# Expert phases with chunks of 8, 24, 24 and 8 token tiles, combination inside the tile loop, and two biases added by VectorE

**Profile.** How to read it: one execution, slowest core, us unless ns; L and a number is a source line. 1 busy time by engine, 2 the same in 40 slices (tenths; PEclk the granted TensorE clock), 3 DMA queues, 4 the chain that set the end, 5 groups by cost and what they waited for, 6 DMA issues and landing times.

```text
span 11469.4 us, 92890 instructions
## 1 busy us (share of the span) xinstructions
PE 8526.6 (74%) x24491; PEld 4076.8 (36%) x24491; DVE 9504.8 (83%) x9883; ACT 7190.6 (63%) x8772; POOL 6366.0 (56%) x3262
## 2 busy tenths in 40 slices
PE   4533567857888777778877888787877778777696
PEld 3322355523333333333333333333333333333464
DVE  7766763369999999999999999999999999999533
ACT  1222222367777777777777777777777777777332
POOL 0000005256676767677667676776766776677452
PEclk7666668989889999999998998999999889999798
DMA  3000002157777777777777777877777777887322
GB/s 89 0 0 0 0 0 73 53 192 266 268 265 263 269 265 270 268 262 269 258 269 268 260 268 263 272 263 261 268 263 265 269 261 262 267 270 271 112 81 60
DMA packets 810511, 2323.40 MB, mean 203 GB/s; under 512 B 117897, under 2 KB 261914, under 8 KB 810058
## 3 DMA queue, kind: packets, MB, share of 16 engines
q1 hardware_dynamic: 793674, 2284.55, 59.2%
q0 software_dynamic: 16384, 33.59, 1.0%
HBM read 2253.57 MB, written 64.23 MB: 202 GB/s over the span
## 4 chain that ended last, share of the span: by engine, by line
DVE 45%; PE 35%; issue 9%; ACT 7%; POOL 3%; DVEq 1%; SPq 0%; DMA 0%; POOLq 0%; ACTq 0%
DVE arena L1952 18%; DVE psum L1942 11%; PE psum L1614 10%; PE psum L1537 6%; PE psum L1112 3%; PE psum L1612 3%; PE psum L1090 2%; ACT psum L1740 2%; DVE arena L1881 1%; ACT L1733 1%; ACT xn L1718 1%; DVE arena L1928 1%; DVE arena L1934 1%; PE psum L1099 1%; DVE stats L1913 1%
## 5 line engine op out<-in xcount | busy, mean ns | idle before, releaser
L1825 POOL TENSOR_TENSOR arena<-arena 128x1024 f32<-128x1024 f32 x2048 | 5061.4, 2474 | 2341.9 <-DVE arena L1952 1872.1
L1614 PE MATMUL psum<-arena,ident 128*128 128x512 f32 x8192 | 4444.4, 668 | 1227.1 <-POOL arena L1825 1220.4
L1952 DVE TENSOR_TENSOR_SCAN arena<-arena,psum 128x1024 f32<-128x1024 f32 x2048 | 4681.4, 2286 | 261.3 <-DVE psum L1942 7.3
L1740 ACT ACTIVATE psum<-arena 128x1024 f32<-128x1024 f32 x2048 | 2091.7, 1022 | 1331.7 <-DVE arena L1952 1329.2
L1614 PEld LDWEIGHTS psum<-arena,ident 128*128 128x128 f32 x8192 | 1586.3, 207 | 3749.2 <-POOL arena L1825 2174.6
L1942 DVE TENSOR_TENSOR psum<-arena,psum 128x1024 f32<-128x1024 f32 x2048 | 2483.1, 1212 | 171.7 <-ACT psum L1740 171.2
L1733 ACT ACTIVATE arena<-arena,m_col 128x1024 f32<-128x1024 f32 x2048 | 2326.3, 1139 | 4.5 <-POOL arena L1851 2.2
L1537 PE MATMUL psum<-arena 128*128 128x512 f32 x2048 | 967.4, 595 | 68.6 <-ACT arena L1661 68.6
L851 POOL MEMSET arena<- 128x8 f32 x2 | 0.2, 104 | 1625.1 <-DVEq L345 1615.5
L1612 PE MATMUL psum<-arena 128*128 128x512 f32 x512 | 395.7, 866 | 363.9 <-DVE arena L1881 358.8
L886 POOL DMA_INDIRECT arena<-expert_rows,arena x256 | 242.8, 948 | 606.8 <-DVE x L1014 358.0
(11 more groups left out here) (243 smaller groups left out, 9818.3 us busy)
## 6 DMA issues: line engine op xcount, KB each, us to landing
arena<-bc_rows SPq DMA_DIRECT2D x4096, 512.0 KB, 5.1
arena<-tap_rows SPq DMA_DIRECT2D x64, 512.0 KB, 5.3
arena<-sorted_rows SPq DMA_DIRECT2D x104, 192.0 KB, 2.7
expert_rows<-arena SPq DMA_DIRECT2D x104, 192.0 KB
sorted_rows<-zero_row SPq DMA_DIRECT2D x4, 2496.0 KB, 20.2
bc_rows<-arena SPq DMA_DIRECT2D x64, 128.0 KB, 1.9
arena<-in_L_attn_fw_in_W_dram SPq DMA_DIRECT2D x36, 128.0 KB, 6.0
arena<-in_L_attn_bw_in_W_dram SPq DMA_DIRECT2D x36, 128.0 KB, 5.8
```

What stands on the lines that cost most here:

```text
L1614: last = nc.tensor.matmul(y_bank[:, cols[g]], ident[:, :], prod[:, q % BUFS, cols[g]], start=False, stop=(s == STATE - 1))
L1740: act.activation(slot_bank[q % 2], b_all[:, q % B_BUFS, :], ACT.Copy).then_inc(b_copied, 1)
L1825: pool.tensor_tensor(prod[:, q % BUFS, :], state[:, q % BUFS, :], c_all[:, q % C_BUFS, :], ALU.mult).then_inc(multiplied, 1)
L1952: nc.vector.tensor_tensor_scan(state[:, q % BUFS, along], decay[:, along], driven[:, along], 0.0, ALU.mult, ALU.add).then_inc(scanned, 1)
```

**Old kernel.**

| what | value |
|---|---|
| median of three runs | 11466.44 us (11465.18 to 11470.92) |
| profiled execution, its own time | 11471.17 us |
| span of its trace | 11469.4 us, 92890 instructions |
| busy: PE, DVE, ACT, POOL | 8526.6 (74%), 9504.8 (83%), 7190.6 (63%), 6366.0 (56%) us |
| clock granted to TensorE, mean | 0.867 of full speed |
| fetches (line 886), both phases | x256, 242.8 us busy, 606.8 us idle before them |

**Task.**

```python
x = x + 0.5 * _L1_ffn_ref(_layernorm(x, axis=-1), gate_w, gate_b, w1, b1, w2, b2)
...
gate_logits = jnp.einsum('bsd,de->bse', x, gate_w) + gate_b
weights = jax.nn.softmax(gate_logits, axis=-1)
top_w, top_idx = jax.lax.top_k(weights, K)          # K = 2 of E = 8 experts
top_w = top_w / jnp.sum(top_w, axis=-1, keepdims=True)
out = jnp.zeros_like(x)
for e in range(E):
    w_e = jnp.sum(jnp.where(top_idx == e, top_w, 0.0), axis=-1)
    h = jax.nn.gelu(jnp.einsum('bsd,dh->bsh', x, w1[e]) + b1[e], approximate=False)
    y = jnp.einsum('bsh,hd->bsd', h, w2[e]) + b2[e]
    out = out + w_e[..., None] * y
```

**Patch.** The chunks become 8, 24, 24 and 8 token tiles (23, 55, 55 and 23 slot tiles, again 156), with a shorter last group in a chunk, 54 groups in place of 52. Twelve of the sixteen combinations move into the tile loop, behind fixed tiles. The gate's bias is added by one VectorE operation over all logits in place of a one-row matmul for each token tile; the second bias is added by VectorE as it empties the result bank, from rows spread over all partitions, in place of a one-row matmul for each slot tile. Table operations are split by chunk.

```diff
-        CHUNKS = 4
         TOKEN_TILES = B * TILES
-        CHUNK_TOKENS = TOKEN_TILES // CHUNKS
+        CHUNK_TOKENS = (8, 24, 24, 8)
+        CHUNKS = len(CHUNK_TOKENS)
+        CHUNK_SLOTS = [(2 * n * P + EXPERTS * (P - 1)) // P for n in CHUNK_TOKENS]
+        TOKEN_AT = [sum(CHUNK_TOKENS[:c]) for c in range(CHUNKS)]
+        SLOT_AT = [sum(CHUNK_SLOTS[:c]) for c in range(CHUNKS)]
+        SLOT_TILES = sum(CHUNK_SLOTS)
         GROUP = 3
-        CHUNK_GROUPS = 13
-        CHUNK_SLOTS = GROUP * CHUNK_GROUPS
-        assert 2 * CHUNK_TOKENS * P + EXPERTS * (P - 1) < (CHUNK_SLOTS + 1) * P
-        GROUPS = CHUNKS * CHUNK_GROUPS
-        SLOT_TILES = CHUNKS * CHUNK_SLOTS
+        slot_groups = [(c, at, min(GROUP, CHUNK_SLOTS[c] - at)) for c in range(CHUNKS) for at in range(0, CHUNK_SLOTS[c], GROUP)]
+        GROUPS = len(slot_groups)
+        assert GROUPS % 2 == 0 and sum(CHUNK_TOKENS) == TOKEN_TILES
+        group_of = [(g, k) for g, (c, at, n) in enumerate(slot_groups) for k in range(n)]
+        chunk_of = [c for c in range(CHUNKS) for t in range(CHUNK_TOKENS[c])]
+        last_group = [max(g for g, one in enumerate(slot_groups) if one[0] == c) for c in range(CHUNKS)]
+        combine_at = {84: 0, 88: 1, 92: 2, 96: 3, 100: 4, 104: 5, 108: 6, 112: 7, 142: 8, 146: 9, 150: 10, 154: 11}
...
-        gate_b = sb("gate_b", [1, EXPERTS])
+        gate_b = sb("gate_b", [P, EXPERTS])
...
-        b2_row = scratch([1, EXPERTS * HID])
+        b2_rows = scratch([P, EXPERTS * HID])
...
+        def by_run(tile, c):
+
+            at, n = EXPERTS * TOKEN_AT[c], CHUNK_TOKENS[c]
+            return tile[:, at:at + EXPERTS * n].rearrange("p (e t) -> p e t", e=EXPERTS)
+
+        def by_tile(tile, c):
+
+            at, n = EXPERTS * TOKEN_AT[c], CHUNK_TOKENS[c]
+            return tile[:, at:at + EXPERTS * n].rearrange("p (t e) -> p e t", e=EXPERTS)
...
-            sp.dma_start(b2_row[:, :].rearrange("o (e h) -> o e h", e=EXPERTS)[:, :, 0:C],
-                         a["L1_ffn_b2"].rearrange("(o e) c -> o e c", o=1)).then_inc(b2_loaded, 16)
+            sp.dma_start(b2_rows[:, :].rearrange("p (e h) -> p e h", e=EXPERTS)[:, :, 0:C],
+                         a["L1_ffn_b2"].rearrange("(o e) c -> o e c", o=1).to_broadcast([P, EXPERTS, C])).then_inc(b2_loaded, 16)
...
-                if t % CHUNK_TOKENS == 0:
-                    last = (t // CHUNK_TOKENS + 1) * CHUNK_GROUPS - 1
+                if t in TOKEN_AT:
+                    last = last_group[chunk_of[t]]
                     for g in (last - 1, last):
                         pool.wait_ge(y_stored[g % 2], 16 * (call * GROUPS // 2 + g // 2 + 1))
...
-            link(nc.vector.tensor_reduce(r_max[:, :], logits, AX_X, ALU.max))
-            nc.vector.tensor_tensor(prob[:, :, :], logits, over(r_max[:, :], EXPERTS), ALU.subtract).then_inc(shifted_ready, 1)
+            link(nc.vector.tensor_tensor(prob[:, :, :], logits, gate_b[:, :].unsqueeze(1).to_broadcast([P, TOKEN_TILES, EXPERTS]), ALU.add))
+            link(nc.vector.tensor_reduce(r_max[:, :], prob[:, :, :], AX_X, ALU.max))
+            nc.vector.tensor_tensor(prob[:, :, :], prob[:, :, :], over(r_max[:, :], EXPERTS), ALU.subtract).then_inc(shifted_ready, 1)
...
-            per_chunk = dict(c=CHUNKS, e=EXPERTS)
-            link(nc.vector.tensor_copy(counts[:, :, :].rearrange("p (c e) t -> p c e t", **per_chunk),
-                                       bank[1][:, :].rearrange("p (c t e) -> p c e t", **per_chunk)))
-            link(nc.vector.tensor_tensor_scan(sofar[:, :, :].rearrange("p s t -> p (s t)"), restart[:, :],
-                                              counts[:, :, :].rearrange("p s t -> p (s t)"), 0.0, ALU.mult, ALU.add))
-            link(nc.vector.tensor_scalar(tiles_int[:, :].bitcast(I32), sofar[:, :, CHUNK_TOKENS - 1], float(P - 1), None, ALU.add))
+            for c in range(CHUNKS):
+                step = nc.vector.tensor_copy(by_run(counts, c), by_tile(bank[1], c))
+            link(step)
+            link(nc.vector.tensor_tensor_scan(sofar[:, :], restart[:, :], counts[:, :], 0.0, ALU.mult, ALU.add))
...
-                nc.vector.tensor_copy(y_out[:, g % 2, :], bank[6 + g % 2][:, 0:GW]).then_inc(y_ready, 1)
-
-            for g in range(2):
-                turned_rows(g)
-            for t in range(UP_LEAD):
-                add_bias(t)
-            for t in range(SLOT_TILES):
-                g, k = divmod(t, GROUP)
-                if k == 1 and g + 2 < GROUPS:
-                    turned_rows(g + 2)
-                if t + UP_LEAD < SLOT_TILES:
-                    add_bias(t + UP_LEAD)
-                if k == 1 and g >= 1:
-                    expert_out(g - 1)
-            expert_out(GROUPS - 1)
-
-            for n in range(FETCHES):
+                first = SLOT_AT[slot_groups[g][0]] + slot_groups[g][1]
+                for k in range(slot_groups[g][2]):
+                    step = nc.vector.tensor_tensor(y_out[:, g % 2, k * C:(k + 1) * C], bank[6 + g % 2][:, k * C:(k + 1) * C],
+                                                   b2_rows[:, bass.ds(expert.pop(first + k), C)], ALU.add)
+                step.then_inc(y_ready, 1)
+
+            def combine(n):
...
                 dve.wait_ge(fetched[n % FETCH_RING], 16 * FETCH * (2 * call + n // FETCH_RING + 1))
...
+            for g in range(2):
+                turned_rows(g)
+            for t in range(UP_LEAD):
+                add_bias(t)
+            for t in range(SLOT_TILES):
+                g, k = group_of[t]
+                if k == 0 and g + 2 < GROUPS:
+                    turned_rows(g + 2)
+                if t + UP_LEAD < SLOT_TILES:
+                    add_bias(t + UP_LEAD)
+                if k == 0 and g >= 1:
+                    expert_out(g - 1)
+                if t in combine_at:
+                    combine(combine_at[t])
+            expert_out(GROUPS - 1)
+            for n in range(len(combine_at), FETCHES):
+                combine(n)
...
-                    nc.tensor.matmul(logits, xnT[:, j // 4, (j % 4) * P:(j % 4 + 1) * P], gate_w[:, :], start=True, stop=False)
-                    last = nc.tensor.matmul(logits, ones[0:1, :], gate_b[:, :], start=False, stop=True)
+                    last = nc.tensor.matmul(logits, xnT[:, j // 4, (j % 4) * P:(j % 4 + 1) * P], gate_w[:, :], start=True, stop=True)
...
-                nc.tensor.matmul(into, ones[0:1, :], b2_row[:, bass.ds(at, C)], start=True, stop=False)
                 pe.wait_ge(hT_ready, tiles_done + t + 1)
                 for c in range(HCH):
                     last = nc.tensor.matmul(into, hidden_T[:, t % 2, c * P:(c + 1) * P], w2[:, bass.ds(at + c * C, C)],
-                                            start=False, stop=(c == HCH - 1))
-                if k == GROUP - 1:
+                                            start=(c == 0), stop=(c == HCH - 1))
```

More of the change, by code:

```diff
@@ L709, in macaron_kernel @@
         slot_of = scratch([P, TOKEN_TILES, EXPERTS])
-        counts = scratch([P, CHUNKS * EXPERTS, CHUNK_TOKENS])
-        sofar = scratch([P, CHUNKS * EXPERTS, CHUNK_TOKENS])
+        counts = scratch([P, CHOICES])
+        sofar = scratch([P, CHOICES])
         r_max = scratch([P, TOKEN_TILES])
@@ L722, in macaron_kernel @@
         first_slot = scratch([P, CHUNKS * EXPERTS])
-        steps_row = scratch([1, CHUNK_SLOTS])
+        steps_row = scratch([1, max(CHUNK_SLOTS)])
         past = scratch([1, SLOT_TILES, EXPERTS - 1])
@@ L732, in macaron_kernel @@
         assert arena_used[0] <= ARENA - 2 * EXPERTS * HID
-        sorted_rows = [nc.dram_tensor(f"sorted_rows{c}", (CHUNK_SLOTS * P, C), F32, kind="Internal").ap() for c in range(CHUNKS)]
-        expert_rows = [nc.dram_tensor(f"expert_rows{c}", (CHUNK_SLOTS * P, C), F32, kind="Internal").ap() for c in range(CHUNKS)]
+        sorted_rows = [nc.dram_tensor(f"sorted_rows{c}", (CHUNK_SLOTS[c] * P, C), F32, kind="Internal").ap() for c in range(CHUNKS)]
+        expert_rows = [nc.dram_tensor(f"expert_rows{c}", (CHUNK_SLOTS[c] * P, C), F32, kind="Internal").ap() for c in range(CHUNKS)]
         moe_weights_loaded = sem("moe_weights_loaded")
@@ L779, in moe_weights_sync @@
             sp.dma_start(gate_w[:, :], a["L1_ffn_gate_w"]).then_inc(moe_weights_loaded, 16)
-            sp.dma_start(gate_b[:, :], a["L1_ffn_gate_b"].rearrange("(o e) -> o e", o=1)).then_inc(moe_weights_loaded, 16)
+            sp.dma_start(gate_b[:, :], a["L1_ffn_gate_b"].rearrange("(o e) -> o e", o=1).to_broadcast([P, EXPERTS])).then_inc(moe_weights_loaded, 16)
             sp.dma_start(b1[:, :, :], a["L1_ffn_b1"]).then_inc(moe_weights_loaded, 16)
@@ L799, in moe_weights_pool @@
                                pattern=[[1, P]], channel_multiplier=-1).then_inc(moe_const, 1)
-            pool.memset(restart[:, :].rearrange("p (s t) -> p s t", t=CHUNK_TOKENS)[:, :, 0:1], 0.0).then_inc(moe_const, 1)
+            for c in range(CHUNKS):
+                pool.memset(by_run(restart, c)[:, :, 0:1], 0.0).then_inc(moe_const, 1)
```

(78 more changed lines are left out.)

**Forecast.** TensorE was taken to bound the expert phases' tile loop. Savings of 65 + 30 + 10 + 50 = 155 us for each phase, 310 us for both, gave 11160 us from 11466.44, 8 times in 10 between 11110 and 11230.

**Effect.** Change in run time: -3.1%.

The changed kernel takes 11107.11 us (median of three runs, 11106.25 to 11108.79) against 11466.44 us: a ratio of 0.9686, 95% interval 0.9664 to 0.9708. It is 359 us faster, 49 us more than the 310 us forecast, and the time lies 3 us under the range.

A forecast was written before the change was run, and what follows sets the result against it.

The forecast's parts named there:

- What sets the pace of the loop: Expert phase's tile loop: TensorE sets the pace at 2.80 us per slot tile; VectorE adds the bias in time spent waiting.
- The price of a one-row matmul: Tile loop: removing the second-bias matmul saves 0.42 us for each of 156 tiles, 65 us for each phase.
- The gate's stage: Gate: removing bias matmuls saves about 32 us a phase, less 2 to 3 us for split table operations and added VectorE operation.
- The loop's start: Before the first rows: 16 scatters for 32 start the loop 20 us sooner; waiting for the second chunk costs 10 us.
- The loop's end: After the tile loop: twelve combinations inside it free buffers for fetches, leaving some 32 us of tail, 50 us less.
- The way to a slower kernel: Tile loop: combinations waiting for late fetches delay TensorE some 14 us at each of 24 places, about 11500 us; slower 0.02.

**Why the prediction was right in direction and too small.**

The main cause of the gain is that the one-row bias matmuls are gone, and the largest part of it is the second bias. Putting that bias back as a one-row matmul, with all else as changed, cost 142.9 of the 359 us (11249.96 us against 11107.11). Putting the gate's one-row matmuls back cost 76.8 us (11183.86). The combinations moved back behind the loop cost 106.9 us (11213.98), and even chunks cost 26.8 us (11133.94). That the four add up to 353 us is partly luck, as each also holds a share of the spread of the scan phase between the expert phases. In the second phase alone they cost 70.1, 38.1, 49.6 and 14.1 us, together 171.9 of 187.8 us. The parts overlap: with the second bias put back, the slower loop hardly waits for the second chunk and leaves a shorter tail, so that 95 us of matmuls show as 70.

Point by point:

- **What sets the pace of the loop: right.** The prediction said that TensorE does and that VectorE has room for the bias. Without the matmul a slot tile went from 2.80 to 2.19 us, and VectorE took the bias over in time that it had spent waiting: its idle time ahead of the first bias fell from 215.8 to 131.1 us in the second phase, and did not vanish.
- **The price of a one-row matmul: the step that failed.** The prediction took the distance from the bias matmul's start to the next matmul's start, 0.42 us for each tile, 65 us for each phase. The runs show 0.61 us, 95 us for each phase. The other 0.19 us lie in the neighbours: turning the hidden rows ahead of it took 0.53 us and takes 0.43, the down matmuls behind it took 0.99 and take 0.90. With the bias put back alone all three returned to the old values. Part of this stood in the trace of the kernel before: at the start of its loop, where no bias matmul follows, turning the hidden rows took 0.44 us (10914.31 to 10914.75), and where one follows 0.53 (10915.61 to 10916.14).
- **Why it costs that much: the one row, not the further matmul.** A bias matmul over 128 rows with the same 128 columns took 0.22 us and left its neighbours at 0.43 and 0.90 us; the kernel took 11160.24 us with it and 11249.96 us with the one-row form. With 128 rows the weight loads of the bias and of the down matmuls start 0.11 and 0.10 us ahead of their matmuls; with one row both start only together with them. So on both sides of the one-row matmul the weights are no longer loaded ahead. The Trainium skill, TensorEngine Tiling (Array Packing), Key Properties, says that a change of the tiling mode drains TensorE. If one row among 128 is such a change, which no row here shows, the late weight loads and the 0.39 us agree with it; why the loads come late stays open.
- **The gate's stage: right in kind, too small by the same step.** The prediction counted the 31.8 us of the bias matmuls' weight loads, 30 us after the added VectorE work. Measured are 38.4 us in the traces. A token tile there took 1.05 us for two matmuls of 0.52 us and takes 0.43 us for one, so the removed one-row matmul again had also slowed the one beside it. A batch of eight token tiles took 10.17 us and takes 5.21, for eight batches 39.7 us, of which the added VectorE work leaves 38.4. The stage runs at a granted clock of 0.50 (1.2 of 2.4 GHz) before and after.
- **The loop's start: right, and its price too low.** The prediction let the loop start 20 us sooner and then wait about 10 us for the second chunk. The first up matmul came 20.3 us sooner after the first scatter. The wait for the second chunk's rows was 12.0 us, and the clock granted after it, 0.50 for 6 us, cost 2.8 us more: the first four steps behind it (up, turn, down, up) took 5.82 us, and the same four take 3.05 us later in the loop. With even chunks that wait is gone and the loop is 15.0 us shorter. So of the 20.0 us that the uneven chunks gain at the start and the 9.2 us at the end, 14 us are left for each phase.
- **The loop's end: right in size and cause, with some luck in the parts.** The tail fell from 87.2 to 37.2 us, 50.0 against 50 forecast. With all combinations after the loop it was 86.8 us again, so what frees it is that combinations return buffers to the fetches early. But the third chunk's fetches began at 11006.55 us, 46.5 us before the loop's end and not 57; the eight batches then ran without a break and issued their last fetch 32 us behind the loop's end, as forecast. The prediction also read the line at 11366.6 us as the first combination; it is that combination's second half, and the first half starts at 11365.5 us, which changes little.
- **The way to a slower kernel did not occur.** It was that combinations wait for late fetches inside the loop and hold up TensorE. A combination took VectorE 2.36 us inside the loop, and TensorE kept its 2.19 us for each tile. VectorE waited for fetched rows only in the four combinations behind the loop (4.75, 7.71, 7.64 and 7.81 us).

The account of the second phase's loop closes to about 1 us: 156 x 0.61 = 95.2 us saved, less 12.0 us of wait and 2.8 us of low clock, gives 80.4 us; the traces show 79.2. The forecast for the same stretch was 55 us. The 24 us there and the 8 us in the gate's stage are nearly all of the 33 us for each phase by which it was short. The scan phase, which the forecast held constant, was 13 us longer in the one profiled execution of the changed kernel; with its code untouched it lay between 8408.7 and 8430.0 us in the experiments, so nothing shows that the change made it longer.

**What to carry to other kernels.**

Price a matmul that is to be removed by the distance between the same points of two rounds with and without it, not from its own start to the next start: a one-row matmul between 128-row ones took 0.61 us of TensorE here, where a 128-row matmul with as many columns took 0.22 us. Where VectorE has slack, it can add a bias as it empties the bank; where it has none, a case that was not run here, a bias spread over 128 rows with weights of 1/128 is the cheaper matmul: the kernel took 11160.24 us with it, 11249.96 us with the one-row form and 11107.11 us with VectorE. When late gathers share a ring of buffers, consume them inside the main loop, and cut the last chunk small, but look at what the second chunk then waits for.

**What the runs showed of the hardware that was not expected.**

- A one-row matmul slows the 128-row matmuls on both of its sides, by about 0.10 us ahead of it and 0.09 us behind it at full clock. Its own weight load and the one behind it start no sooner than their matmuls, where the weight loads of the 128-row matmuls started about 0.1 us ahead of theirs without it.
- In the gate's stage TensorE was granted 0.50 of its clock (1.2 GHz) over 36 us before (10790 to 10826 us) and 18 us after (10600 to 10618 us), although its records show it busy all of that time.
- After a wait of 12.0 us in mid-loop the granted clock was 0.50 for the next 6 us (10734 to 10740 us) and 1.00 from 10741 us on, and the step behind an up matmul came after 1.86 us in place of 0.86 us.
